# A vision tower with routed experts: up-projections from rounded splits, two adds in flight, other groups in the last norm, later embedding turns

## The chip, the cores and the metric

One core of one Trainium2 chip runs the whole kernel in one launch. The time is that of the device in microseconds for one execution; the median of three runs is given. Engines: PE is TensorE (PEld its weight loads), ACT ScalarE, DVE VectorE, POOL GpSimd, SP SyncE, which only issues transfers here.

## The reference, cut to what matters

64 images of 3 x 128 x 128 give 64 tokens each, 4096 in all, of width 192, all in float32.

```python
x = einsum(patches, patch_w) + patch_b; x = layernorm(x, g, b) + position      # embedding
x = ff(x); x = windows(x) + identity; x = ff(x) + x                            # tower
h = layernorm(h + grouped_attention(h))
scores = softmax(h @ gate_w.T); topw, topi = top_k(scores, 2)                  # 16 experts, 2 per token
y = sum over chosen e of w_e * (silu(h @ w1[e].T) * (h @ w3[e].T)) @ w2[e].T   # inner width 512
z = (silu(h @ sw1.T) * (h @ sw3.T)) @ sw2.T                                    # shared expert, width 1024
h = layernorm(h + y + z)
```

## The kernel before, in words

Each engine has one hand-written program, ordered by semaphores. A `Signal` counts items: `done(j)` is the count after item j, `recycled(j)` the count at which item j may reuse its buffer. `Fori` loops are hardware loops.

**Embedding.** Eight tiles of 512 tokens (`embed_mm`, L663: 6 blocks of 128 pixels, 4 blocks of tokens). VectorE adds the bias and normalises (`embed_norm`, from L1560), GpSimd multiplies and adds (L2065, L2068), TensorE turns the tokens (`embed_tr`, L672), ScalarE copies them. TensorE's order is products of tile t+1, turns of tile t, so the turns wait for GpSimd. Between its tiles VectorE makes rounded splits of tile 0 (L519 to L531, after tile 4) and of the feed-forward weights (L1577 after tile 5, two more after tile 6). SP loads patches two tiles ahead, into two buffers (L574).

**Rounded splits.** In the feed-forward and in the shared expert a float32 operand is held as a high part, rounded to fp32r, and a low part, the rest; a product is then high x high, high x low and low x high, each one fp32r instruction.

**Routed experts.** Sorted by expert, the token rows and their padding fill 79 tiles (`ET`) of 128 rows in the tensor `sorted_rows`; `emap` holds the expert of each tile. Twelve experts' weights are loaded during the shared expert; the last four (`LATE`) go where the shared weights lay, once these are used (L1507, on ScalarE's queue); `need`, read by `weights_at`, says whether a tile needs them. One expert's columns are w1 (512), w3 (512), a block of 512 that holds the last 64 rows of w1 on the upper 64 partitions and those of w3 on the lower 64, and w2. Per tile j TensorE does `ex_main` for g = 0 and 1 (L1136, float32, 128 rows x 512 columns), between them the turns of tile j-1's hidden rows (L1151) and of tile j+1's rows (L1126, L1127), then `ex_rest` (the tails, 64 rows each, L1144) and the down projection of tile j-1 (L1158). ScalarE copies the turned hidden rows (L1486), the turned rows (L1479 to L1481) and the tail block (L1474) and does SiLU (L1491); VectorE multiplies (L1986) and scales the rows by their gates (L1995). GpSimd adds the scaled rows into `acc_rows` in HBM with an indirect DMA (L2222), and waits until it has landed before the next, as two tiles can hold the same token. SP loads the rows of a tile four tiles ahead (L628).

**Last norm.** When all adds have landed SP loads `acc_rows` in eight tiles; VectorE does the statistics (L2010, L2016) and factors of the tiles of a group (`FIN_GROUPS`), ScalarE normalises 192 columns an instruction (L1525), VectorE those of the last tile (L2039), and SP stores tile by tile (L644).

## Time and profile before

| | |
|---|---|
| median of 3 runs | 1344.25 us (1343.95 to 1344.47) |
| the profiled execution, its own time | 1342.76 us |
| its span, first to last instruction | 1340.8 us |
| TensorE busy | 1230.4 us, 92% |
| VectorE, ScalarE, GpSimd busy | 584.3 (44%), 581.6 (43%), 447.0 us (33%) |
| mean granted clock of TensorE | 0.973 |

Busy time is the union of an engine's instructions. A record of TensorE lasts longer than the step to the next one, since matmuls are pipelined; a float32 matmul leaves two records, an fp32r one leaves one. "Idle before, releaser" is the time in which an engine had nothing running, and what ended it.

### The profile page before, as it was taken

The numbers are of one execution on the slowest core, as the hardware profiler recorded it, in microseconds if no ns is written. First come the engines' busy times: TensorE is split into PE (matmuls) and PEld (weight loads), VectorE is DVE, ScalarE is ACT, GpSimd is POOL, SyncE is SP. The second block draws the span as 40 slices with busy tenths as digits, with TensorE's granted clock in tenths as the row PEclk, the third lists the DMA queues.
The fourth block names the chain that finished last, engine by engine and source line by source line (L and its number), as shares of the span: only waits on it lengthen the run. The fifth ranks groups of instructions, "written<-read, shape, count | busy, mean of one in ns | idle before, by whom it ended". The sixth has DMA issues, their size and how long they took to land.

```text
span 1340.8 us, 22051 instructions
## 1 busy us (share of the span) xinstructions
PE 1230.4 (92%) x7266; PEld 925.0 (69%) x7266; DVE 584.3 (44%) x1483; ACT 581.6 (43%) x1180; POOL 447.0 (33%) x383
## 2 busy tenths in 40 slices
PE   5989997899997999999799999999999999999980
PEld 5977886566665888888787888885555555555550
DVE  3574553556565565667646222232222222222224
ACT  0205553565654555444543222214444444444433
POOL 1343443553622336122033774001333323333330
PEclk9989998899999999999899999999999999999995
DMA  9391000000002000000000755205222222222226
GB/s 313 120 277 40 1 1 0 1 2 1 0 1 72 17 1 1 1 1 1 1 1 12 266 197 131 87 24 180 42 42 40 42 40 42 42 41 40 39 24 191
DMA packets 55983, 79.66 MB, mean 59 GB/s; under 512 B 5696, under 2 KB 50016, under 8 KB 52704
## 3 DMA queue, kind: packets, MB, share of 16 engines
q1 hardware_dynamic: 38752, 56.58, 13.6%
q0 software_dynamic: 14624, 14.36, 7.2%
q10 hardware_dynamic: 2528, 7.62, 1.8%
q8 instruction: 56, 0.92, 0.3%
q14 instruction: 23, 0.19, 0.0%
HBM read 50.03 MB, written 28.51 MB: 59 GB/s over the span
## 4 chain that ended last, share of the span: by engine, by line
PE 63%; DVE 6%; issue 6%; ACT 4%; DMA 1%; POOL 1%; ACTq 0%; SPq 0%; DVEq 0%; POOLq 0%
PE PS L1079 10%; PE PS L1136 10%; PE PS L1158 9%; PE PS L1144 6%; PE PS L1090 6%; PE PS L721 4%; PE PS L1151 3%; PE PS L733 3%; PE PS L736 2%; PE PS L784 1%; PE PS L774 1%; ACT mem L1290 1%; PE PS L802 1%; PE PS L823 1%; ACT mem L1525 1%
## 5 line engine op out<-in xcount | busy, mean ns | idle before, releaser
L2222 POOL DMA_INDIRECT acc_rows<-mem x79 | 123.1, 1558 | 360.6 <-DVE mem L1995 160.8
L1986 DVE TENSOR_TENSOR mem<-mem,PS 128x512 f32<-128x512 f32 x79 | 54.3, 688 | 286.4 <-ACT mem L1491 286.4
L1136 PE MATMUL PS<-mem 128*128 x316 | 161.8, 593 | 0.9 <-ACT mem L1481 0.9
L1079 PE MATMUL PS<-rows_split,shared_split 128*128 128x512 f32 x640 | 162.2, 402 | 0.0
L1158 PEld LDWEIGHTS PS<-mem 128*128 128x128 f32 x632 | 100.5, 189 | 60.1 <-issue 60.1
L1079 PEld LDWEIGHTS PS<-rows_split,shared_split 128*128 128x128 f32 x640 | 118.4, 188 | 21.6
L721 PE MATMUL PS<-x_split,ff_split 128*128 128x512 f32 x480 | 127.3, 396 | 2.2 <-issue 2.2
L1621 DVE TENSOR_TENSOR ff_inner<-mem,ff_inner 128x512 fp32r<-128x512 f32 x96 | 80.0, 833 | 104.8 <-ACT ff_inner L1255 104.6
L1158 PE MATMUL PS<-mem 128*128 x632 | 123.8, 339 | 0.8 <-ACT mem L1486 0.8
L1486 ACT COPY mem<-PS 128x512 f32<-128x512 f32 x79 | 46.3, 586 | 169.6 <-PE PS L1151 169.6
L1252 ACT ACTIVATE mem<-PS,mem 128x512 f32<-128x512 f32 x96 | 66.2, 690 | 95.3 <-PE PS L721 94.2
L721 PEld LDWEIGHTS PS<-x_split,ff_split 128*128 128x128 f32 x480 | 89.8, 188 | 24.0 <-issue 2.9
L1090 PE MATMUL PS<-mem 128*128 128x192 f32 x512 | 93.1, 326 | 5.2 <-POOL mem L2191 5.2
L1090 PEld LDWEIGHTS PS<-mem 128*128 128x128 f32 x512 | 85.7, 189 | 10.7 <-POOL mem L2191 6.6
L1449 ACT ACTIVATE mem<-PS 128x512 f32<-128x512 f32 x64 | 38.3, 599 | 121.9 <-PE PS L1079 121.8
L1144 PE MATMUL PS<-mem 64*128 64x512 f32 x316 | 89.2, 641 | 0.0
L733 PE MATMUL PS<-ff_inner,ff_split 128*128 128x512 f32 x288 | 82.2, 394 | 1.4 <-DVE ff_inner L1621 1.4
L663 PE MATMUL PS<-mem 128*128 128x192 f32 x384 | 69.1, 344 | 8.6 <-DMA mem<-in_patches 8.6
L1946 DVE TENSOR_TENSOR mem<-mem,PS 128x512 f32<-128x512 f32 x48 | 33.0, 688 | 100.0 <-PE PS L1079 93.5
L663 PEld LDWEIGHTS PS<-mem 128*128 128x128 f32 x384 | 67.9, 204 | 8.6 <-issue 8.6
L2206 POOL DMA_INDIRECT sorted_rows<-mem x64 | 61.8, 966 | 23.3 <-issue 18.6
L1151 PEld LDWEIGHTS PS<-mem 128*128 128x128 f32 x316 | 39.3, 141 | 42.9 <-issue 40.6
(297 smaller groups left out, 2201.8 us busy)
## 6 DMA issues: line engine op xcount, KB each, us to landing
mem<-in_experts SPq DMA_DIRECT2D x12, 1152.0 KB, 9.6
mem<-in_patches SPq DMA_DIRECT2D x8, 1536.0 KB, 7.3
sorted_rows<-mem SPq DMA_DIRECT2D x1, 7742.0 KB, 31.7
mem<-sorted_rows SPq DMA_DIRECT2D x79, 98.0 KB, 1.9
mem<-in_experts ACTq DMA_DIRECT2D x4, 1152.0 KB, 9.4
acc_rows<-mem SPq DMA_DIRECT2D x8, 384.0 KB, 3.0
mem<-acc_rows SPq DMA_DIRECT2D x8, 384.0 KB, 7.0
out_dram<-mem SPq DMA_DIRECT2D x8, 384.0 KB, 2.6
```

Source lines behind the costliest of these rows:

```text
L663: mm = pe.matmul(PS[:, 2 * b + j // 2, D * (j % 2):D * (j % 2) + D], patches[:, b, k, P * j:P * j + P], wpatch[:, k, :], start=k == 0, sto ...
L721: mm = pe.matmul(PS[:, up_bank(n), :], ff1s[:, w, P * m:P * m + P], s["xs"][:, t % 2, x, :], start=i == 0, stop=i == 4)
L733: pe.matmul(PS[:, 2 * b, :], w2[:, m, part, :], inner[:, half, :], start=m == 0 and i == 0, stop=m == FC - 1 and i == 2)
L1079: mm = pe.matmul(PS[:, 2 + 2 * (m % 2) + g, :], shs[:, w, g, P * m:P * m + P], sx[:, b, x, :], start=i == 0, stop=i == 4)
L1090: mm = pe.matmul(PS[:, 6 + j // 2, D * (j % 2):D * (j % 2) + D], gg[:, m % 2, P * j:P * j + P], shw2[:, m, :], start=m == 0 and j % 2 == 0 ...
L1136: pe.matmul(PS[:, 2 * g + b, :], exT[:, b, 0, :], mem[:, bass.ds(w + MI * g, MI)], start=True, stop=False)
L1144: pe.matmul(PS[:, 2 * g + b, :], exT[tail, b, 1, :], ew[tail, b, :], start=False, stop=True).then_inc((e_h1, e_h3)[g].sem, 1)
L1151: tr = pe.transpose(PS[:, 5, P * q:P * q + P], eg[:, b, P * q:P * q + P], ident)
L1158: mm = pe.matmul(PS[:, 6 + b, 0:D], egT[:, b, P * q:P * q + P], mem[:, bass.ds(w + 3 * MI + D * q, D)], start=q == 0, stop=q == MI // P - 1)
L1252: act.activation(s["hid"][:, n % 2, :], up, ACT.Gelu_apprx_tanh, bias=bias)
L1621: dve.tensor_tensor(inner[:, 1, :], s["hid"][:, n % 2, :], plain(inner[:, 0, :]), ALU.subtract)\
L2222: pool.indirect_dma_start(ACC, bass.IndirectOffsetOnAxis(ap=tokidx[:, b:b + 1], axis=0), ey[:, b, :], None, compute_op=ALU.add).then_inc(e ...
```

## The change

Four edits. (1) For each expert tile ScalarE copies 1536 weight columns to fp32r (`ex_split_high`), VectorE subtracts to get the low part (`ex_split_low`), both two tiles ahead; the turned rows are split in the same way (`ex_turned`, `ex_low_rows`), their last 64 columns being loaded twice, by a second transfer, so that they are turned to both halves of the partitions at once. `ex_main` becomes three fp32r matmuls for each g, `ex_rest` six of 64 rows. The turn of tile 0 and its splits are put in front of the last down projection and the last sum of the shared expert. The last four experts are loaded from SP's queue, the last store of the shared result from ScalarE's; `HEAD` is 8 instead of 4. (2) GpSimd waits for the add before the last, and for the last one only where the table `order` says so: its entry counts all adds before where a tile begins a new expert or holds no tokens, and one fewer else. (3) `FIN_GROUPS` becomes 2, 3 and 3 tiles, and VectorE normalises tiles 6 and 7. (4) `embed_tr(t - 2)` follows `embed_mm(t)`, unrolled over all tiles, and the first patches are loaded in two halves.

```diff
-        FIN_GROUPS = ((0, 1, 2), (3, 4, 5), (6, 7))
+        FIN_GROUPS, FIN_ACT = ((0, 1), (2, 3, 4), (5, 6, 7)), 6
...
-        HEAD = 4
+        HEAD, EX_FIRST = 8, 0
...
+        def ex_turn_bank(j):
+            return 0 if j is EX_FIRST else 4
...
-            load_patches(0, 0)
+            for n, done in enumerate((patch_half, patch_in[0])):
+                sp.dma_start(patches[:, 0, :, 2 * P * n:2 * P * n + 2 * P], d["patches"][0:1]
+                             .rearrange("o p c n -> (o p) c n")[:, :, 2 * P * n:2 * P * n + 2 * P]).then_inc(done, 16)
...
+            def rows_in(row, b):
+                for at, cols in ((0, slice(0, D)), (D, slice(DM, D))):
+                    sp.dma_start(xg[:, b, at:at + cols.stop - cols.start], XS[bass.ds(row, P), cols]).then_inc(e_in[b], 16)
...
-                        sp.dma_start(xg[:, b, :], XS[b * P:b * P + P, :]).then_inc(e_in[b], 16)
+                        rows_in(b * P, b)
+                if t == last:
+                    sp.wait_ge(s_dn.sem, s_dn.done(SC * NT - 1))
+                    for e in range(NE - LATE, NE):
+                        sp.dma_start(mem[:, e * EW:(e + 1) * EW], d["experts"][e]).then_inc(lastw_in, 16)
+                    break
...
-                sp.dma_start(xg[:, b, :], XS[bass.ds(j * P, P), :]).then_inc(e_in[b], 16)
+                rows_in(j * P, b)
...
-            def embed_mm(t, b, i):
-                pe.wait_ge(patch_in[b], 16 * (i + 1))
+            def embed_mm(t, b):
+                pe.wait_ge(patch_half if t == 0 else patch_in[b], 16 * (t // 2 + 1))
...
+                    if t == 0 and j == BPT // 2:
+                        pe.wait_ge(patch_in[0], 16)
...
-            embed_mm(0, 0, 0)
-            pe.wait_ge(late_in, 64)
-            with pe.Fori(0, NT // 2 - 1) as i:
-                embed_mm(2 * i + 1, 1, i)
-                embed_tr(2 * i, 0)
-                embed_mm(2 * i + 2, 0, i + 1)
-                embed_tr(2 * i + 1, 1)
-            embed_mm(last, 1, NT // 2 - 1)
+            for t in range(NT):
+                embed_mm(t, t % 2)
+                if t == 1:
+                    pe.wait_ge(late_in, 64)
+                if t >= 2:
+                    embed_tr(t - 2, t % 2)
...
+            def ex_turn(j):
+                bank = ex_turn_bank(j)
+                pe.wait_ge(e_in[j % AHEAD], 32 * (j // AHEAD + 1))
+                pe.wait_ge(e_xl.sem, e_xl.recycled(j))
+                pe.transpose(PS[:, bank, 0:P], xg[:, j % AHEAD, 0:DM], ident)
+                pe.transpose(PS[:, bank, P:2 * P], xg[:, j % AHEAD, DM:2 * DM], ident).then_inc(e_tr.sem, 1)
...
+                if t == last:
+                    pe.wait_ge(s_xt.sem, s_xt.done(last))
+                    ex_turn(EX_FIRST)
...
-            def ex_turn(j):
-                pe.wait_ge(e_in[j % AHEAD], 16 * (j // AHEAD + 1))
-                pe.wait_ge(e_xt.sem, e_xt.recycled(j))
-                pe.transpose(PS[:, 4, 0:P], xg[:, j % AHEAD, 0:DM], ident)
-                pe.transpose(PS[0:DT, 4, P:2 * P], xg[:, j % AHEAD, DM:D], ident).then_inc(e_tr.sem, 1)
...
-            def ex_main(j, b, g, w):
...
+            def ex_main(j, b, g):
...
+                cols = slice(MI * g, MI * g + MI)
...
+                    pe.wait_ge(e_w.sem, e_w.done(j))
+                    pe.wait_ge(e_xl.sem, e_xl.done(j))
...
-                pe.matmul(PS[:, 2 * g + b, :], exT[:, b, 0, :], mem[:, bass.ds(w + MI * g, MI)],
-                          start=True, stop=False)
+                pe.matmul(PS[:, 2 * g + b, :], ex_high[:, b, 0, :], ew[b][:, 0, cols], start=True, stop=False)
+                pe.matmul(PS[:, 2 * g + b, :], ex_low[:, b, 0, :], ew[b][:, 0, cols], start=False, stop=False)
+                if g == 0:
+                    pe.wait_ge(e_wl.sem, e_wl.done(j))
+                pe.matmul(PS[:, 2 * g + b, :], ex_high[:, b, 0, :], ew[b][:, 1, cols], start=False, stop=False)
...
-                pe.wait_ge(e_w.sem, e_w.done(j))
-                for g in range(2):
-                    tail = slice(DT * g, DT * g + DT)
-                    pe.matmul(PS[:, 2 * g + b, :], exT[tail, b, 1, :], ew[tail, b, :],
-                              start=False, stop=True).then_inc((e_h1, e_h3)[g].sem, 1)
+                for s, x in ((0, ex_low), (1, ex_high), (0, ex_high)):
+                    for g in range(2):
+                        tail = slice(DT * g, DT * g + DT)
+                        mm = pe.matmul(PS[:, 2 * g + b, :], x[tail, b, 1, :], ew[b][tail, s, 2 * MI:3 * MI],
+                                       start=False, stop=s == 0 and x is ex_high)
+                        if s == 0 and x is ex_high:
+                            mm.then_inc((e_h1, e_h3)[g].sem, 1)
...
+            def ex_split_high(j, b, met=None):
...
+                w = weights_at(act, j, met)
+                act.wait_ge(e_h3.sem, e_h3.recycled(j))
+                act.copy(ew[b][:, 0, :], mem[:, bass.ds(w, 3 * MI)]).then_inc(e_w.sem, 1)
...
+            def ex_turned(j, b):
+                bank = ex_turn_bank(j)
+                act.wait_ge(e_tr.sem, e_tr.done(j))
+                act.wait_ge(e_h3.sem, e_h3.recycled(j))
+                act.copy(ex_high[:, b, :, :], PS[:, bank, 0:2 * P].rearrange("p (k n) -> p k n", k=2)).then_inc(e_xt.sem, 1)
...
-            def ex_step_act(j, b, met=None, first=False, final=False):
+            def ex_step_act(j, b, met=None, first=False, ahead=2):
...
-                if not final:
+                if ahead:
...
-                    ex_tails(j + 1, 1 - b, met)
...
+                if ahead == 2:
+                    ex_split_high(j + 2, b, met)
...
+            act.wait_ge(scattered, NT)
...
-            act.wait_ge(s_up.sem, s_up.done(SC * NT - 1))
-            ex_tails(0, 0, met_act)
-            ex_turned(0, 0)
+            ex_split_high(EX_FIRST, 0, met_act)
+            ex_turned(EX_FIRST, 0)
+            ex_split_high(1, 1, met_act)
...
-            for e in range(NE - LATE, NE):
-                act.dma_start(mem[:, e * EW:(e + 1) * EW], d["experts"][e]).then_inc(lastw_in, 16)
-            for j in range(HEAD):
+            act.dma_start(ACC[last * TT:TOK, :].rearrange("(j p) n -> p j n", p=P), zo).then_inc(s_acc, 16)
+            for j in range(HEAD - 2):
...
-            with act.Fori(HEAD // 2, (ET - 1) // 2) as i:
+            with act.Fori(HEAD // 2 - 1, (ET - 3) // 2) as i:
...
-            ex_step_act(ET - 1, 0, final=True)
+            ex_step_act(ET - 3, 0)
+            ex_step_act(ET - 2, 1, ahead=1)
+            ex_step_act(ET - 1, 0, ahead=0)
...
+            def ex_split_low(j, b, w):
+                dve.wait_ge(e_w.sem, e_w.done(j))
+                dve.tensor_tensor(ew[b][:, 1, :], mem[:, bass.ds(w, 3 * MI)], plain(ew[b][:, 0, :]), ALU.subtract)\
+                    .then_inc(e_wl.sem, 1)
...
+            def ex_low_rows(j, b):
+                bank = ex_turn_bank(j)
+                dve.wait_ge(e_xt.sem, e_xt.done(j))
+                dve.tensor_tensor(ex_low[:, b, :, :], PS[:, bank, 0:2 * P].rearrange("p (k n) -> p k n", k=2),
+                                  plain(ex_high[:, b, :, :]), ALU.subtract).then_inc(e_xl.sem, 1)
...
+                if t == last:
+                    dve.wait_ge(r_done, 1)
+                    ex_split_low(EX_FIRST, 0, weights_at(dve, EX_FIRST))
+                    ex_low_rows(EX_FIRST, 0)
...
+            ch(dve.tensor_scalar(order, c("tiles"), -1.0, None, ALU.add))
+            ch(dve.tensor_tensor(order_new[:, 1:ET], all_ends[:, 1:ET], all_ends[:, 0:ET - 1], ALU.not_equal))
+            ch(dve.tensor_scalar(order_new[:, 0:1], c("tiles")[:, 0:1], 0.0, None, ALU.is_equal))
...
+            ch(dve.tensor_scalar(order, order, 1, None, ALU.arith_shift_right))
+            ch(dve.tensor_scalar(all_ends, all_ends, float(NE), None, ALU.is_equal))
...
+            ch(dve.tensor_copy(order_f, order))
+            ch(dve.tensor_tensor(order_new, order_new, all_ends, ALU.max))
+            ch.join()
+            ch(dve.tensor_tensor(order_f, order_f, order_new, ALU.add))
+            ch.join()
+            ch(dve.tensor_scalar(order, order_f, 16.0, None, ALU.mult))
...
-            ex_hidden(0, 0)
-            with dve.Fori(0, (ET - 1) // 2) as i:
-                ex_hidden(2 * i + 1, 1)
-                ex_rows(2 * i, 0)
-                ex_hidden(2 * i + 2, 0)
-                ex_rows(2 * i + 1, 1)
+            def ex_step_dve(j, b, first=False, ahead=2):
+                if ahead:
+                    ex_low_rows(j + 1, 1 - b)
+                w = weights_at(dve, j + 2) if ahead == 2 else None
+                ex_hidden(j, b)
+                if not first:
+                    ex_rows(j - 1, 1 - b)
+                if ahead == 2:
+                    ex_split_low(j + 2, b, w)
...
+            ex_split_low(1, 1, weights_at(dve, 1))
+            ex_step_dve(0, 0, first=True)
+            with dve.Fori(0, (ET - 3) // 2) as i:
+                ex_step_dve(2 * i + 1, 1)
+                ex_step_dve(2 * i + 2, 0)
+            ex_step_dve(ET - 2, 1, ahead=1)
+            ex_step_dve(ET - 1, 0, ahead=0)
             ex_rows(ET - 1, 0)
...
-            for j in range(BPT):
-                n = BPT * last + j
-                dve.tensor_scalar(fout[:, last, j, :], fin[:, last, j, :], fmv[:, n, 0:1], frstd[:, n:n + 1],
+            for n in range(BPT * FIN_ACT, NB):
+                t, j = divmod(n, BPT)
+                dve.tensor_scalar(fout[:, t, j, :], fin[:, t, j, :], fmv[:, n, 0:1], frstd[:, n:n + 1],
...
-            def ex_add(j, b):
+            pool.wait_ge(gates_ready, GATE_STEPS)
...
+            def ex_landed(b, adds):
...
+                if adds is not None:
+                    pool.wait_ge(e_acc[b], 16 * adds)
+                pool.sem_inc(e_added.sem, 1)
...
+            def ex_add(j, b, others):
...
+                if others is not None:
+                    pool.wait_ge(e_acc[1 - b], others)
+                    pool.sem_inc(met_pool, 1)
...
-            def ex_landed(b, i):
...
-                pool.wait_ge(e_acc[b], 16 * (i + 1))
-                pool.sem_inc(e_added.sem, 1)
...
-            with pool.Fori(0, ET // 2) as i:
-                for b in range(2):
-                    ex_add(2 * i + b, b)
-                    ex_landed(b, i)
-            ex_add(ET - 1, 0)
-            ex_landed(0, ET // 2)
+            def others_landed(j):
+                return pool.value_load(order[0:1, bass.ds(j, 1)], min_val=16, max_val=16 * ET)
...
+            ex_landed(0, None)
+            ex_add(0, 0, None)
+            ex_landed(1, None)
+            ex_add(1, 1, 16)
+            ex_landed(0, 1)
+            ex_add(2, 0, 16)
+            with pool.Fori(1, ET // 2) as i:
+                for b in (1, 0):
+                    j = 2 * i + 2 - b
+                    ex_landed(b, i + 1 - b)
+                    ex_add(j, b, others_landed(j))
+            ex_landed(1, ET // 2)
+            ex_landed(0, ET // 2 + 1)
```

Left out of it: where the buffers lie, the names of the semaphores, and functions that only move.

## Rows read from the trace of the kernel before

**Rows 1.** Busy time by stage: length, PE, PEld, DVE, ACT, POOL, clock, DMA
```profile
1000.00:1290.00 290.00, 290.00 (x1294) 169.42 (x1293) 72.25 (x236) 139.62 (x354) 91.84 (x59) 1.00 0.28 40
```

**Rows 2.** Timeline of one expert tile on PE: start, length, line
```profile
1098.86 1.02 PE L1136 MATMUL PS<-mem 128*128 x2
...
1101.32 1.13 PE L1144 MATMUL PS<-mem 64*128 64x512 f32 x4
1102.38 1.57 PE L1158 MATMUL PS<-mem 128*128 x8
1103.79 1.02 PE L1136 MATMUL PS<-mem 128*128 x2
```

**Rows 3.** Timeline of the embedding, PE, DVE and POOL
```profile
34.75 9.94 PE L663 MATMUL PS<-mem 128*128 128x192 f32 x48
...
44.73 1.02 DVE L1560 TENSOR_TENSOR mem<-PS,mem 128x384 f32<-128x384 f32 x2 [8.35 <-PE PS L663]
...
53.40 1.02 DVE L1560 TENSOR_TENSOR mem<-PS,mem 128x384 f32<-128x384 f32 x2 [2.36 <-PE PS L663]
...
63.88 1.02 DVE L1560 TENSOR_TENSOR mem<-PS,mem 128x384 f32<-128x384 f32 x2 [4.18 <-PE PS L663]
...
70.12 0.42 DVE L519 CAST x_split<-mem 128x512 fp32r<-128x512 f32 x1
...
75.78 1.02 DVE L1560 TENSOR_TENSOR mem<-PS,mem 128x384 f32<-128x384 f32 x2
...
99.22 1.02 DVE L1560 TENSOR_TENSOR mem<-PS,mem 128x384 f32<-128x384 f32 x2 [7.05 <-PE PS L663]
...
107.50 1.83 POOL L2068 TENSOR_TENSOR mem<-mem 128x768 f32<-128x768 f32 x1
...
110.68 0.27 PE L672 MATMUL PS<-mem 128*128 128x128 f32 x1
```

**Rows 4.** Timeline of the last two adds, POOL
```profile
1302.31 1.56 POOL L2222 DMA_INDIRECT acc_rows<-mem  x1 [3.15 <-DVE mem L1995]
1306.89 1.56 POOL L2222 DMA_INDIRECT acc_rows<-mem  x1 [3.02 <-DMA acc_rows<-mem]
```

**Rows 5.** Timeline of the last norm, DVE and ACT
```profile
1317.92 1.14 DVE L2010 BATCH_NORM_STATS2 mem<-mem 128x6 f32<-128x192 f32 x4 [1.66 <-DMA mem<-acc_rows]
...
1324.17 12.37 ACT L1525 ACTIVATE mem<-mem 128x192 f32<-128x192 f32 x28 [22.02 <-DVE mem L2033]
...
1331.77 1.24 DVE L2039 TENSOR_SCALAR mem<-mem 128x192 f32<-128x192 f32 x4
```

**Rows 6.** Groups by line, 1000 to 1290: busy us, mean ns
```profile
L1136 PE MATMUL PS<-mem 128*128 x236 | 120.7, 593 | 0.0
```

**Rows 7.** The chain of waits, shared expert: start, us, what
```profile
891.36 2.28 PE PS L1079 x10
```

**Rows 8.** Stretch inside the tails, L1144 alone: PE, PEld, clock, DMA
```profile
1101.40:1101.60 0.20, 0.20 (x2) 0.20 (x4) 1.00 0.00 0
```

**Rows 9.** Three single lines: durations min/median/max in ns
```profile
L1226 ACT CAST ff_split<-mem x1: 1474/1474/1474, 57.0 to 57.0; 128x1536 fp32r<-128x1536 f32 x1
...
L1577 DVE TENSOR_TENSOR ff_split<-mem,ff_split x1: 1756/1756/1756, 82.0 to 82.0; 128x1536 fp32r<-128x1536 f32 x1
...
L1786 DVE TENSOR_TENSOR mem<-PS,mem x8: 423/425/425, 550.1 to 651.0; 128x256 f32<-128x256 f32 x8
```

**Rows 10.** The adds, L2222: from issue to landing
```profile
DMA to landing us min/median/max: 3.4/3.5/5.3
```

**Rows 11.** Timeline around 112, POOL and DVE
```profile
111.76 1.26 POOL L526 TENSOR_TENSOR x_split<-mem,x_split 128x512 fp32r<-128x512 f32 x1
...
111.83 1.74 DVE L1621 TENSOR_TENSOR ff_inner<-mem,ff_inner 128x512 fp32r<-128x512 f32 x1 [6.29 <-ACT ff_inner L1255]
```

**Rows 12.** Loads of expert rows, L628: from issue to landing
```profile
DMA to landing us min/median/max: 1.8/1.9/13.6
```

**Rows 13.** Patches issued at 18.2, L574: from issue to landing
```profile
DMA to landing us min/median/max: 12.9/12.9/12.9
```

More of the change, by code:

```diff
@@ L326, in build @@
         need_f, need = work(ET), work(ET).bitcast(I32)
+        all_ends, order_f, order_new, order = work(ET), need_f, work(ET), work(ET).bitcast(I32)
         up3 = work(TT)
[L329 removed]
+        ex_high = Region(work.at - TT, CONSTS).rounded("ex_x_high", 2 * 2 * P, b=2, k=2)
         work = Region(H2, SHWORK)
[L331 to L332 removed]
+        xg = work(AHEAD * 2 * DM, b=AHEAD)
+        ew = [work.rounded("ex_weights0", 2 * 3 * MI, s=2)]
+        esil, eg = work(2 * MI, b=2), work(2 * MI, b=2)
+        work = Region(SHWORK, SHWORK + 6 * TT + BPT * D + 4 * TT)
+        ew.append(work.rounded("ex_weights1", 2 * 3 * MI, s=2))
+        assert work.at == SHWORK + 6 * TT
+        ex_low = work.rounded("ex_x_low", 2 * 2 * P, b=2, k=2)
+        work.at = SHWORK + 6 * TT + BPT * D
+        egT = work(2 * MI, b=2)
         ey = work(2 * D, b=2)
         egate = work(2)
[L335 to L338 removed]
         work = Region(0, SHW)
@@ L1467, in _ @@
                 sh_tile_act(t, t % 2, t < last)
-            def ex_tails(j, b, met=None):
-                w = weights_at(act, j, met)
-                act.wait_ge(e_h3.sem, e_h3.recycled(j))
-                act.copy(ew[:, b, :], mem[:, bass.ds(w + 2 * MI, MI)]).then_inc(e_w.sem, 1)
-            def ex_turned(j, b):
-                act.wait_ge(e_tr.sem, e_tr.done(j))
-                act.wait_ge(e_h3.sem, e_h3.recycled(j))
-                act.copy(exT[:, b, 0, :], PS[:, 4, 0:P])
-                act.copy(exT[0:DT, b, 1, :], PS[0:DT, 4, P:2 * P])
-                act.copy(exT[DT:P, b, 1, :], PS[0:DT, 4, P:2 * P]).then_inc(e_xt.sem, 1)
             def ex_hidden_turned(j, b):
@@ L1520, in _ @@
                 for t in tiles:
-                    if t == last:
+                    if t >= FIN_ACT:
                         continue
@@ L2044, in _ @@
         def _(pool):
-            for s in (em_mul, em_tok, ffs[0]["x"], ffs[1]["x"], w_y, w_kb, g_x, e_added):
+            for s in (em_mul, em_tok, ffs[0]["x"], ffs[1]["x"], w_y, w_kb, g_x):
                 s.start(pool)
```

41 lines of the change are left out of this document (17 added, 24 removed).

## The prediction

> **What bounds the kernel now.** First the busy time by stage: in the stretch of the expert loop shown TensorE is busy in all of its 290 us, at the full granted clock, while VectorE is busy in 72 and ScalarE in 140 [rows 1]. Then the timeline of one expert tile on TensorE: the first up-projection product of tile after tile starts 4.93 us apart (1098.86, 1103.79), and between them its instructions follow each other without a wait [rows 2]. So the 79 expert tiles, nearly 30% of the span, cost what TensorE needs for one of them. A gain there has to come off TensorE, and counts 79 times.
>
> The embedding stage is another matter. There TensorE stands still behind each tile's normalisation and the multiply and add on GpSimd, because the turns of a tile stand between the products of its successors; the products of the last tile end as VectorE can start on them at 99.22, and the last turn runs at 110.68 [rows 3]. The end of the kernel is a chain of its own: adds, statistics, factors, 28 normalising instructions on ScalarE [rows 4, 5].
>
> **The up-projections: TensorE.** Now a tile has two full-height products in plain float32. Each is two records of 512 columns; two records last 1.02 from first start to last end and one alone 0.59, so a record costs 0.43 and a product 0.85 [rows 2, 6]. In rounded form a product of 512 columns costs 0.228 (ten in 2.28) [rows 7]. Three of those in place of one: 0.68, a saving of 0.17, twice: 0.34. The two half-height tails (64 rows each) are four float32 records between 1101.32 and 1102.38 [rows 2]. Four in sequence would need 1.71; they take 1.06, and a cut through their middle shows two in flight all the time [rows 8]. So the upper and the lower half of the array work side by side: two steps of 0.43, and 0.2 around them where the shape of the array changes. After the change there are six tails, alternating between the halves. Bounds: side by side, three steps of 0.228 = 0.68 (saves 0.17); one after the other, six steps = 1.37 (costs 0.51). I take side by side, since the float32 tails on the same halves do it; no row shows it for rounded operands. The transposes and the down projection stay (the tail's transpose grows from 64 to 128 stationary columns, and 128 columns stream in both). TensorE's tile: 4.93 - 0.34 - 0.17 = 4.42, a gain of 0.51.
>
> **The same, on the engines that pay for it.** ScalarE has 139.6/59 = 2.37 us a tile now [rows 1]. The high half of 1536 weight columns is a cast of 1.47 [rows 9]; even with nothing credited for the tail copy and the three small copies that it replaces, 3.84 is below 4.42. VectorE has 72.25/59 = 1.22 now; the low half is a subtraction of 1.76, the low half of the rows one from PSUM of 256 columns, 0.42 [rows 9]: 3.40. Both are hidden by TensorE, by 0.6 and 1.0. Order matters as much. Call T the end of a tile's last tail. Then SiLU ends at T+0.7, the high split of the tile after next at T+2.2, VectorE's hidden product at T+1.4 and its scaled rows (they wait for the down projection) at T+2.0, the low split at T+3.95, the low rows at T+4.4. TensorE wants these at T+5.9. So 1.5 us of slack: hidden, unless VectorE slips by more each tile.
>
> **Adds.** One add now starts 4.58 after the one before, 3.5 to land and some 1.0 until GpSimd starts the next [rows 4, 10]; at 4.42 a tile, such a chain would set the pace. The change keeps two in flight inside an expert. Then an add needs about 1.56 to issue, 0.2 for the signal, 0.75 for VectorE's rows and 0.8 to start: 3.3, under 4.42. The reference's own routing of these inputs fills 74 tiles of 79, with 15 changes of expert and 5 empty tiles, so some 20 adds still wait. Each slips by 0 to 0.3, mostly near the end, where experts have one or two tiles: +1.
>
> VectorE's low split reads two operands in SBUF. Rows show what that does: a subtraction of 512 columns that began 0.07 after a GpSimd subtraction lasted 1.74, until GpSimd was done and its own 0.7 had passed [rows 11]. The Trainium skill, SBUF — State Buffer, section Who interferes with whom, has it as a lock: a VectorE instruction with two SBUF inputs and a GpSimd instruction that reads SBUF exclude each other, and the one issued first goes on; the trace agrees for arithmetic, and for an indirect DMA's issue no row shows it. Here the low split starts at T+2.2 and the add at about T+2.85, so GpSimd would be the one to wait, until T+3.95. That costs the adds 1.1 and they have 1.1 left, so my value is 0; the worse end is a rival below.
>
> **Start of the expert stage.** Part of tile 0's work moves ahead of the last down projection, and two splits move in front of the first product, on VectorE also ahead of the last sum of the shared expert; I take 0, within -2 and +2. The last four experts move to SP's queue, and the rows of tiles 4 to 7 queue behind 4.6 MB there. A row load that met that transfer now took 13.6 us [rows 12]; from 911 the data comes in at about 925, when the turn of tile 4 is due (T of tile 0 is near 914, plus 2 x 4.42 + 2.7): +1. Two loads of rows per tile instead of one are issued four tiles ahead and cost nothing.
>
> Sum of the expert stage: 78 x 0.51 = 39.8, less 1 and 1: 37.8.
>
> **Embedding.** Tile 2's products can start once tile 1's are done (near 25) and its patches are in. Those were issued at 18.2 and took 12.9, so they landed at 31.1 while the queues were full [rows 13]; the first half-load lets tile 0 start and end some 2 us earlier, and so this load. I take 29.5 (28.5 to 31.1), against 34.75 [rows 3]. The products take 9.94 as there, after the idle stretch; then a tile of products and turns takes 8.67 (44.73 to 53.40), with no wait for GpSimd. Tile 4 is on VectorE at 57.5. From there VectorE is the limit: normalisation 6.24 (63.88 to 70.12), tile 0's split 5.66 (to 75.78), tile 5 6.24, the low split of the first weights 1.76, tile 6 6.24, two further splits 1.3: tile 7 starts at 84.9, against 99.22. The rest of the chain (tokens 10.1 later, last turn 1.4 after) is as before: a gain of 14, with ends 12 and 17. The gate table's additional small steps on VectorE, before the last shared tile, are some eight of 0.2, inside a gap of nearly 2: 0.
>
> **Last norm.** The first factors wait for 12 blocks of statistics now and for 8 then, but the steps between them still wait for tile 2's load, which came at 1317.9 [rows 5]: ScalarE starts near 1322 instead of 1324.2. It has 24 instructions instead of 28 at 0.44, with a short wait for the second group; VectorE does two tiles at 0.3 a block beside it [rows 5]. End 2 earlier (1 to 3).
>
> **Sum.** 14 + 37.8 + 2 = 53.8. The profiled execution took 1342.8 (its span 1340.8, 2 around it): 1289.0; against the median of 1344.25, 1.5 higher, 1290.4. I forecast 1290.
>
> **Rivals.**
> 1. The tails run one after the other. Then a tile costs 5.10, the expert stage 78 x 0.17 = 13 more than now, less the 16 from both ends, plus the 2 of the adds and loads: 1343. For it: no rounded product on half the array is in the trace. Against: the float32 tails on the same halves do run side by side [rows 8]. 8%.
> 2. The adds or VectorE set the pace, at 4.6 to 4.75: the gain is 0.18 to 0.33 a tile, 1304 to 1315. For it: an add that can slip by 1.1 only, landing times up to 5.3, and rows loads of 256-byte pieces beside them [rows 10]. The Trainium skill, DMA: Bandwidth & Descriptors, section Specifications, asks for 512 bytes or more a piece, as below that the engine reads before it writes; no row shows a load of such pieces here. 15%.
> 3. Slower: VectorE's low split is blocked as in [rows 11]. It decides where VectorE's 3.40 becomes more than 5.14 (4.93 plus 16/78), that is from a split of 3.5 us. If the subtraction is stretched as the blocked one was, 1.74 for 0.69, it lasts 4.4 and a tile takes 6.1: 78 x 1.1 = 86 slower, less 16: 1414. If instead it waits once a tile for an add's issue of 1.56 [rows 4], VectorE's tile is 4.96: 78 x 0.03 more than now, less 16, some 1331. Against: only one such instruction a tile, and it starts ahead of the add. 4% and 3%. The second of these is what the lock of the Trainium skill named above gives with GpSimd first.
> 4. The embedding gains next to nothing, since patches land late again for each tile: 1290 + 12 = 1302. 2%.
>
> **Chances and range.** The forecast's own case has 0.68: embedding 12 to 17, tile gain 0.42 to 0.60, ends: 1280 to 1300. Rival 2 takes the range up to 1314; what lies above (rivals 1 and 3) is 0.15, below 1277 some 0.04. Within 0.2% (2.7 us, about what a measurement of this kernel can tell from no change) lies most of rival 1. Faster 0.90, same 0.05, slower 0.05.
>
> **What the profile will show.** Up-projection records of 0.39 in place of 0.59, six half-height records in 0.9 per tile, tile to tile 4.42; a low split of 1.76 on VectorE, and GpSimd's add issue longer than 1.56 if the lock holds; the wait in front of the third product none; turns of the embedding without a wait for GpSimd, and the last at 96 to 97; ScalarE's last norm from about 1270. I am wrong if the tails take 1.5, if VectorE fills the tile, or if TensorE waits for the rows' low half.

## The result, and the profile after

The changed kernel took 1310.56 us (median of 4, 1308.12 to 1311.50) against 1344.1 (1343.48 to 1344.47): ratio 0.9752, 95% interval 0.9738 to 0.9767. Faster, by 33.5 us where 53.8 were forecast. The 20 us between are the subject of what follows. The profiled execution took 1308.12, its span 1306.3, against a span of 1340.8 before. All times here are of executions at the usual granted clock; one of experiment 3's six, 1428.45 with a lower one, is left out.

**The expert loop.** The stretch of [rows 1], then one tile on TensorE as in [rows 2]:

```profile
1000.00:1290.00 290.00, 269.04 (x1577) 209.07 (x1576) 207.70 (x422) 176.82 (x244) 145.41 (x63) 0.97 0.36 58
```

```profile
1102.79 0.53 PE L1163 MATMUL PS<-ex_weights,ex_x_high 128*128 128x512 f32 x1
1103.16 0.39 PE L1164 MATMUL PS<-ex_weights,ex_x_low 128*128 128x512 f32 x1
1103.39 0.39 PE L1167 MATMUL PS<-ex_weights,ex_x_high 128*128 128x512 f32 x1
...
1105.05 0.50 PE L1174 MATMUL PS<-ex_weights,ex_x_low 64*128 64x512 f32 x2
1105.39 0.63 PE L1174 MATMUL PS<-ex_weights,ex_x_high 64*128 64x512 f32 x4
1105.96 1.57 PE L1190 MATMUL PS<-mem 128*128 x8
1107.23 0.53 PE L1163 MATMUL PS<-ex_weights,ex_x_high 128*128 128x512 f32 x1
```

From tile to tile it is 4.44 (1102.79, 1107.23), forecast 4.42. Each of the new full-height products steps by 0.23, and the six half-height tails lie between 1105.05 and 1106.02: 0.97 in all, so two at a time. In the first row the loop now ends inside the window (TensorE's last instruction starts at 1268.25), which is why TensorE shows 269 and not 290. From the fifth tile to the last the first product of every tile follows that of the tile before by 4.43 or 4.44, so nothing holds TensorE up while the loop runs.

**Who waits for whom on the way.** The low split on VectorE, the add on GpSimd that falls beside it, and the add's line over the whole stage (second block: shortest, median and longest in ns, then what ended GpSimd's idle time and how often):

```profile
1103.96 1.76 DVE L1989 TENSOR_TENSOR ex_weights<-mem,ex_weights 128x1536 fp32r<-128x1536 f32 x1 [0.31 <-ACT ex_weights L1472]
...
1104.53 2.62 POOL L2302 DMA_INDIRECT acc_rows<-mem  x1 [1.73 <-DMA acc_rows<-mem]
```

```profile
L2302 POOL DMA_INDIRECT acc_rows<-mem x79: 1550/2619/2862, 927.0 to 1273.6; - x79
its engine sat idle before it (us, times) until:
  DMA acc_rows<-mem: 152.8, 74
  DVE mem L2053: 109.0, 4
```

The subtraction keeps its 1.76; the add's issue, 1.56 in [rows 4], has a median of 2.62. Here it ends 1.43 after the subtraction's end (1105.72), nearly the whole length of an issue: GpSimd, which started second, waited. The same trace holds the opposite case. The last three adds have no subtraction beside them and take 1.55, and one that began when a subtraction had 0.38 left (1092.12, the subtraction from 1090.74) took 1.81 and again ended 1.43 after it.

**The start of the stage** has a stall that the kernel before does not have:

```profile
912.10 0.43 ACTq L1536 DMA_DIRECT2D acc_rows<-mem  x1
...
919.15 0.68 DVE L2044 TENSOR_TENSOR mem<-mem,PS 128x512 f32<-128x512 f32 x1
...
925.38 0.15 DVE L2049 COPY mem<-mem 128x1 f32 x1 [5.55 <-POOLq L2294]
...
926.97 2.36 POOL L2302 DMA_INDIRECT acc_rows<-mem  x1 [103.64 <-DVE mem L2053]
...
928.39 0.47 PE L1163 MATMUL PS<-ex_weights,ex_x_high 128*128 128x512 f32 x1 [4.24 <-DVE ex_x_low L1995]
...
930.09 0.78 PE L1163 MATMUL PS<-ex_weights,ex_x_high 128*128 128x512 f32 x1
```

The granted clock of TensorE, the column ahead of the last two, a little behind it:

```profile
930.00:932.00 2.00, 2.00 (x8) 1.25 (x8) 1.36 (x2) 0.86 (x2) 0.00 (x0) 0.50 0.52 80
```

**The embedding and what follows it** (compare [rows 3]): products of tiles 0 to 2, VectorE on tile 7, turns of tile 6, the grouped attention's products of merged weights (L723, L727; in the kernel before they lay between 102.94 and 108.25), the first ten feed-forward products, GpSimd's last step for tile 7, and that tile's turns.

```profile
8.92 10.83 PE L685 MATMUL PS<-mem 128*128 128x192 f32 x48 [8.92 <-DMA mem<-in_patches]
20.54 8.07 PE L685 MATMUL PS<-mem 128*128 128x192 f32 x48 [0.79 <-DMA mem<-in_patches]
31.65 9.72 PE L685 MATMUL PS<-mem 128*128 128x192 f32 x48 [3.04 <-DMA mem<-in_patches]
...
87.91 1.01 DVE L1591 TENSOR_TENSOR mem<-PS,mem 128x384 f32<-128x384 f32 x2
...
91.60 0.47 PE L694 MATMUL PS<-mem 128*128 128x128 f32 x1 [4.03 <-POOL mem L2137]
...
93.36 1.78 PE L723 MATMUL PS<-mem 128*128 128x192 f32 x4
...
97.03 1.80 POOL L2137 TENSOR_TENSOR mem<-mem 128x768 f32<-128x768 f32 x1
...
102.52 4.52 PE L741 MATMUL PS<-x_split,ff_split 128*128 128x512 f32 x10
106.88 0.27 PE L694 MATMUL PS<-mem 128*128 128x128 f32 x1
```

Busy time over that stretch and a later one, before and then after, with the granted clock again ahead of the last two columns:

```profile
90.00:112.00 22.00, 20.77 (x106) 17.13 (x105) 8.14 (x32) 7.33 (x21) 10.97 (x8) 0.92 0.73 209
400.00:440.00 40.00, 32.43 (x270) 21.26 (x269) 20.11 (x36) 19.57 (x39) 9.28 (x11) 0.96 0.25 73
```

```profile
90.00:112.00 22.00, 19.20 (x63) 13.95 (x64) 6.12 (x24) 7.95 (x13) 9.35 (x8) 0.62 0.47 133
400.00:440.00 40.00, 33.37 (x239) 22.11 (x237) 18.01 (x31) 18.12 (x36) 10.51 (x12) 0.87 0.24 73
```

**The end.** The last two adds as in [rows 4], then ScalarE's normalising and SP's first load as in [rows 5]:

```profile
1269.24 1.55 POOL L2302 DMA_INDIRECT acc_rows<-mem  x1 [2.77 <-DMA acc_rows<-mem]
1273.59 1.55 POOL L2302 DMA_INDIRECT acc_rows<-mem  x1 [2.79 <-DMA acc_rows<-mem]
...
1277.19 7.10 SPq L659 DMA_DIRECT2D mem<-acc_rows  x8
...
1288.61 3.61 ACT L1556 ACTIVATE mem<-mem 128x192 f32<-128x192 f32 x8 [20.51 <-DVE mem L2102]
1293.69 7.12 ACT L1556 ACTIVATE mem<-mem 128x192 f32<-128x192 f32 x16 [1.47 <-DVE mem L2102]
```

**The difference of the two spans, 34.5, stage by stage.** Each line is a difference of two stretches, one of each trace.

| stretch | before | after | gain | forecast |
|---|---|---|---|---|
| start to the first expert product | 911.65 | 911.36 | 0.3 | 14 |
| of which: start to the turns of tile 7 | 110.68 | 106.88 | 3.8 | 14 |
| first expert product to the last down projection | 390.6 | 356.9 | 33.7 | 37.8, with the next line |
| last down projection to the load of the sums | 8.2 | 8.9 | -0.8 | |
| load of the sums to the end | 30.35 | 29.1 | 1.2 | 2 |

Of the 19 us by which the spans miss the forecast, nearly 14 are the embedding's, 5 the expert stage's and 1 the last norm's. Single traces differ, though: the changed kernel and experiments 1, 3 and 4 run the same products up to the first expert product, and it starts at 910.9 to 913.2 in them, the turns of tile 7 at 106.9 to 108.9; in experiment 5, which differs up to there by one subtraction on VectorE, the two are at 908.0 and 105.6. So the first row says that the embedding's gain is gone, and not that exactly 0.3 of it is left.

### The profile page after: what moved, and what is told of

The parts are those of the page before. It is cut to its first block, busy times and chain, and to the rows that moved or that the text cites. A ratio compares the mean times of both kernels' runs of the same rounds, so it can differ in the third digit from the quotient of the medians.

```text
span 1306.3 us, 23677 instructions
## 1 busy us (share of the span) xinstructions
PE 1199.4 (92%) x7582; PEld 973.9 (75%) x7582; DVE 752.3 (58%) x1655; ACT 623.5 (48%) x1018; POOL 509.5 (39%) x384
## 4 chain that ended last, share of the span: by engine, by line
PE 56%; DMA 7%; issue 6%; DVE 6%; ACT 4%; POOL 1%; DVEq 0%; ACTq 0%; POOLq 0%; SPq 0%
PE PS L1099 10%; PE PS L1190 7%; DMA acc_rows<-mem 6%; PE PS L1110 6%; PE PS L1174 4%; PE PS L741 4%; PE PS L753 3%; PE PS L1163 2%; PE PS L1164 2%; PE PS L1167 2%; PE PS L1183 2%; PE PS L756 2%; PE PS L804 1%; PE PS L794 1%; ACT mem L1319 1%
## 5 line engine op out<-in xcount | busy, mean ns | idle before, releaser
L2302 POOL DMA_INDIRECT acc_rows<-mem x79 | 186.4, 2360 | 265.4 <-DMA acc_rows<-mem 152.8
L1989 DVE TENSOR_TENSOR ex_weights<-mem,ex_weights 128x1536 fp32r<-128x1536 f32 x79 | 138.9, 1758 | 30.5 <-ACT ex_weights L1472 30.5
L1190 PE MATMUL PS<-mem 128*128 x632 | 123.8, 339 | 0.8 <-ACT mem L1514 0.8
L1472 ACT CAST ex_weights<-mem 128x1536 fp32r x79 | 116.8, 1479 | 14.8 <-issue 4.5
L1190 PEld LDWEIGHTS PS<-mem 128*128 128x128 f32 x632 | 100.5, 189 | 29.9 <-issue 29.9
L1490 ACT ACTIVATE mem<-PS 128x512 f32<-128x512 f32 x64 | 38.3, 599 | 122.2 <-PE PS L1099 122.0
L1110 PEld LDWEIGHTS PS<-mem 128*128 128x128 f32 x512 | 85.6, 189 | 11.0 <-POOL mem L2260 6.6
L1163 PE MATMUL PS<-ex_weights,ex_x_high 128*128 128x512 f32 x158 | 79.5, 503 | 6.0 <-DVE ex_x_low L1995 4.2
L1519 ACT ACTIVATE mem<-PS 128x512 f32<-128x512 f32 x79 | 47.2, 597 | 77.5 <-PE PS L1174 77.5
L685 PEld LDWEIGHTS PS<-mem 128*128 128x128 f32 x384 | 66.7, 201 | 13.3 <-issue 12.2
```

Source lines behind the costliest of these rows:

```text
L685: mm = pe.matmul(PS[:, 2 * b + j // 2, D * (j % 2):D * (j % 2) + D], patches[:, b, k, P * j:P * j + P], wpatch[:, k, :], start=k == 0, sto ...
L1110: mm = pe.matmul(PS[:, 6 + j // 2, D * (j % 2):D * (j % 2) + D], gg[:, m % 2, P * j:P * j + P], shw2[:, m, :], start=m == 0 and j % 2 == 0 ...
L1163: pe.matmul(PS[:, 2 * g + b, :], ex_high[:, b, 0, :], ew[b][:, 0, cols], start=True, stop=False)
L1190: mm = pe.matmul(PS[:, 6 + b, 0:D], egT[:, b, P * q:P * q + P], mem[:, bass.ds(w + 3 * MI + D * q, D)], start=q == 0, stop=q == MI // P - 1)
L1472: act.copy(ew[b][:, 0, :], mem[:, bass.ds(w, 3 * MI)]).then_inc(e_w.sem, 1)
L1989: dve.tensor_tensor(ew[b][:, 1, :], mem[:, bass.ds(w, 3 * MI)], plain(ew[b][:, 0, :]), ALU.subtract)\
```

## The experiments

Ratios are to the kernel before, run on the same chip. Where no other is named, an edit is made to the changed kernel, and its time is to be held against 1310.56.

**1. The count of landed adds, started early.** In the changed kernel `e_added`, by which VectorE knows that it may reuse an add's buffers, no longer gets its first two counts at the kernel's start but by `ex_landed(b, None)` on GpSimd, behind its wait for all stores to `acc_rows`. The last of these is issued at 912.10 and took 13.07 to land. The experiment puts the counts back to the start.

```diff
-            for s in (em_mul, em_tok, ffs[0]["x"], ffs[1]["x"], w_y, w_kb, g_x):
+            for s in (em_mul, em_tok, ffs[0]["x"], ffs[1]["x"], w_y, w_kb, g_x, e_added):
...
-            ex_landed(0, None)
...
-            ex_landed(1, None)
```

> The changed kernel, but the count that lets VectorE write its first two scaled rows is given by GpSimd at the start of the kernel, as in the kernel before, and not after its wait for the last store of the shared result. Theory 1: that moved count alone makes VectorE stand for 5.5 us at 920 and TensorE for 4.2, followed by a stretch at half clock; without it 4 to 7 us less than the changed kernel, near 1305. Rival: the first add still cannot start before the store has landed at 925, so VectorE waits for the landing of add 0 at its third tile instead, and the gain is 0 to 2 us.

1305.63 (1303.80 to 1306.83), ratio 0.9713 [0.9699, 0.9727]: 4.9 less. First expert product to last down projection takes 352.4 instead of 356.9, though the store lands as late as before (the first add starts at 926.84). So theory 1 holds. The rival is there in small: VectorE now waits 2.58 at its third scaled rows (932.33), and TensorE 1.07 behind that, where the changed kernel had 5.55 and 4.24.

**2. The embedding as before**: the old order of turns (shown) and the first patches in one load (as in 7).

```diff
-            for t in range(NT):
+            embed_mm(0, 0)
+            pe.wait_ge(late_in, 64)
+            for t in range(1, NT):
                 embed_mm(t, t % 2)
-                if t == 1:
-                    pe.wait_ge(late_in, 64)
-                if t >= 2:
-                    embed_tr(t - 2, t % 2)
+                if t < last:
+                    embed_tr(t - 1, (t - 1) % 2)
```

> The changed kernel with the embedding of the kernel before: tile t turned behind the products of t + 1, first patches in one load. Theory 1 (the earlier start of the towers is mostly spent at half clock and on late patches): 0.3 to 3.8 us slower than the changed kernel. Rival, the prediction's own term: 12 to 17 us slower.

1311.36 (1309.77 to 1312.16), 0.9755 [0.9742, 0.9768]: 0.8 above the changed kernel, less than the two intervals can tell apart. Its first expert product is at 913.5, against 910.9 to 913.2 in the traces with the new embedding. So the embedding's edit is worth 0 to 2 us and not 14. That 913.5 also lies 1.8 behind the one trace of the kernel before, which is no more than traces of one program differ by.

**3. One add in flight**: `ex_add(j)`, then the wait for it, for every tile.

```diff
+            with pool.Fori(0, ET // 2) as i:
+                for b in range(2):
+                    ex_add(2 * i + b, b, None)
+                    landed(b, 16 * (i + 1))
+            ex_add(ET - 1, 0, None)
+            landed(0, 16 * (ET // 2 + 1))
```

> The changed kernel with one add in flight: GpSimd waits for each add to land before the next. Theory 1: an issue that waits for VectorE's subtraction lands about 4.6 us after it started, and the next starts 0.8 later; adds come 4.6 to 5.4 us apart, slower than TensorE's 4.43, so 20 to 60 us slower than the changed kernel. Rival: adds find their gap in VectorE's work by themselves, follow each other at 4.4 to 4.5, and the kernel is within 5 us of the changed one.

1409.81 (1402.60 to 1414.45), 1.0526 [1.0485, 1.0567]: 99 us slower than the changed kernel and slower than the kernel before. More than either view expected. Its adds and VectorE's first step of the scaled rows, over the kernel:

```profile
1103.14 3.10 POOL L2302 DMA_INDIRECT acc_rows<-mem  x1 [2.89 <-DVE mem L2053]
1109.42 2.83 POOL L2302 DMA_INDIRECT acc_rows<-mem  x1 [3.19 <-DVE mem L2053]
1115.33 2.95 POOL L2302 DMA_INDIRECT acc_rows<-mem  x1 [3.08 <-DVE mem L2053]
```

```profile
L2049 DVE COPY mem<-mem 128x1 f32 (+1 forms) x79 | 12.0, 152 | 167.7 <-POOLq L2310 162.1 <-POOLq L2294 5.5
```

The adds are some 6.0 apart, not 4.58. It is a ring: the add's landing frees VectorE's scaled rows, these start the add, and right behind them on VectorE stands the subtraction, which then falls on every issue. It takes a while to close. From the fifth to the 21st tile TensorE keeps its 4.44, while the adds come 4.4 to 4.8 apart and fall behind; from there on every tile takes 5.8 to 6.1.

**4. The old groups of the last norm** (3, 3 and 2 tiles, VectorE only the last).

> The changed kernel with the last norm's groups of before (3, 3, 2 tiles, VectorE normalises one). Theory 1: 1 to 2 us slower than the changed kernel (from the last add's landing to the end 29.2 us after, 30.4 before). Rival: no difference, as the end is the stores' either way.

1311.88 (1311.80 to 1313.93), 0.9768 [0.9754, 0.9782]: 1.3 slower, which the intervals alone would not tell from nothing. The trace does: from the load of the sums (1279.49) to the end (1310.0) it takes 30.5, against 29.1 in the changed kernel and 30.35 in the kernel before.

**5. No low half of the expert weights.** Left out: the subtraction of 1536 columns on VectorE, and the three products that use its result (two full-height, one pair of tails). The rest of the low terms stays.

```diff
-                dve.wait_ge(e_w.sem, e_w.done(j))
-                dve.tensor_tensor(ew[b][:, 1, :], mem[:, bass.ds(w, 3 * MI)], plain(ew[b][:, 0, :]), ALU.subtract)\
-                    .then_inc(e_wl.sem, 1)
...
-                pe.matmul(PS[:, 2 * g + b, :], ex_high[:, b, 0, :], ew[b][:, 1, cols], start=False, stop=False)
...
-                for s, x in ((0, ex_low), (1, ex_high), (0, ex_high)):
+                for s, x in ((0, ex_low), (0, ex_high)):
```

> The changed kernel without the low part of the expert weights: VectorE's subtraction of 1536 columns and the three products of a tile that use it are left out (two of 512 columns, one pair of half-height ones). Theory 1 (GpSimd's issue of an add waits while VectorE reads two operands from SBUF): the issue falls from 2.6 to 1.56 us for all adds, and the tile from 4.43 to 4.43 - 3 x 0.228 = 3.75 us, so near 1310 - 53 = 1257, up to 1270 where adds that wait for each other now set the pace. Rival: the issue is long for another reason (two adds in the queue, smaller row loads) and stays at 2.4 or more.

1254.44 (1254.00 to 1257.24), 0.9337 [0.932, 0.9353]. Its tiles, and its adds:

```profile
1101.89 0.52 PE L1163 MATMUL PS<-ex_weights,ex_x_high 128*128 128x512 f32 x1
...
1105.63 0.53 PE L1163 MATMUL PS<-ex_weights,ex_x_high 128*128 128x512 f32 x1
```

```profile
L2297 POOL DMA_INDIRECT acc_rows<-mem x79: 1551/1555/1647, 924.8 to 1218.8; - x79
```

The tile is 3.74: 0.70 less, which is three steps of 0.23 (two products and one pair of tails, side by side). And all 79 issues are back at 1.55, with two adds in flight and the row loads in two transfers as before. With the two lengths seen in the changed kernel itself, that leaves the subtraction as what lengthened the issue.

**6. The same with one add in flight** (the edits of 3 and 5 together; the same part is left out as in 5).

> As the kernel without the low split, and with one add in flight. Theory 1 (the 100 us that one add in flight cost came from the subtraction that VectorE starts just before each add's issue): adds follow each other every 4.5 to 4.7 us as in the kernel before, issue 1.56, total 1315 to 1330. Rival: one add in flight costs as much by itself, with VectorE's rows in the chain: over 1380.

1324.30 (1322.86 to 1325.14), 0.9846 [0.9831, 0.9861]: 70 above 5, against 99 between 3 and the changed kernel.

```profile
1100.13 1.56 POOL L2297 DMA_INDIRECT acc_rows<-mem  x1 [2.95 <-DVE mem L2048]
...
1123.05 1.55 POOL L2297 DMA_INDIRECT acc_rows<-mem  x1 [2.99 <-DVE mem L2048]
```

Five adds further in 22.9: 4.58 each, the very pace of [rows 4]. With TensorE able to do 3.74, 78 x 0.84 = 66 of the 70. One add in flight sets a pace of 4.58 a tile without the subtraction, and of 6.0 with it once the ring is closed. Theory 1 holds.

**7. The first patches in one load** (`load_patches(0, 0)` as in the kernel before), turns in the new order.

> The changed kernel with the first patches loaded in one transfer again. Theory 1 (two half loads delay all loads behind them, ScalarE's by 2.4 us, and VectorE's start by 7): tile 1 and VectorE start earlier, tile 2's patches still land near 31, so the kernel is 0 to 1.5 us faster. Rival, the prediction's: the half loads bring tile 2 forward, and without them it is 1 to 2 us slower.

1309.20 (1308.86 to 1311.03), 0.9739 [0.9726, 0.9753]: 1.4 below the changed kernel, within the intervals. Tile 2's products start at 30.75 instead of 31.65, and VectorE is on tile 7 at 87.83 instead of 87.91. So the two half-loads bring nothing, and the rival falls.

**8. Three mends**: 1 and 7, and the merged-weight products issued ahead of the turns of tile 6, where TensorE stood still.

```diff
-            embed_tr(last - 1, 0)
-
             pe.wait_ge(pm_copied, 1)
...
             mm.then_inc(pm_made, 1)
+            embed_tr(last - 1, 0)
```

> The changed kernel with three mends: first patches in one load, the count for VectorE's first rows given early, and the products that merge weights put ahead of the turns of embedding tile 6, so that TensorE does not stand for 4 us and then work at half clock. Theory 1: 5 from the count and 4 to 6 from the merge at full clock, 1299 to 1302. Rival: what the embedding gains is given back before the expert stage, as in the changed kernel, and it is at 1304 to 1306.

1302.44 (1301.73 to 1303.82), 0.9687 [0.9674, 0.97]: 3.2 below 1 and just above the range of theory 1, but not by its mechanism. Moving the products did not keep the clock up:

```profile
90.33 1.11 PE L717 MATMUL PS<-mem 128*128 128x192 f32 x4 [1.81 <-ACT mem L1263]
91.38 1.22 PE L721 MATMUL PS<-mem 128*128 128x64 f32 x4
92.53 1.94 PE L717 MATMUL PS<-mem 128*128 128x192 f32 x4
```

Four products of 192 columns take 1.11 and then 1.94. Four of 64 columns take 1.22, where the kernel before needs 0.80. These products wait for copies on ScalarE (L1263), so TensorE still stands for 1.81, and the granted clock falls at 91.5. It stays at the lower level for 13.6 us, where it is 17.1 in the changed kernel.

**9. TensorE kept busy.** 38 turns of the identity matrix in the 4.03 in which TensorE stood ahead of the turns of tile 6, which then overwrite their result.

```diff
+            pe.wait_ge(em_xt.sem, em_xt.recycled(last - 1))
+            for _ in range(38):
+                pe.transpose(PS[:, 6, 0:P], ident, ident)
             embed_tr(last - 1, 0)
```

> The changed kernel with 38 turns of the identity matrix on TensorE, each 0.107 us at full clock, in the 4.03 us in which it stood still ahead of the turns of tile 6 (87.5 to 91.6); their result is overwritten by those turns. Theory A, the half clock that follows that stand is what spends the embedding's gain: the merge products take 5.3 instead of 9.2 and the first ten feed-forward products 2.6 instead of 4.5, the turns of tile 7 start near 101 instead of 106.88, and some 3 to 6 us of that are left at the end: 1305 to 1308 against 1310.56. Theory B, the gain is handed back later whatever the embedding does, since the half clock then falls on a later stage: the turns start near 101, the first expert product within 1 of 911.4, and the time stays within 2 of 1310.6.

1304.12 (1296.88 to 1305.81), 0.9696 [0.9672, 0.9721]: 6.4 less, for work that computes nothing.

```profile
87.98 4.31 PE L717 MATMUL PS<-mem 128*128 128x128 f32 x38
...
93.14 1.01 PE L726 MATMUL PS<-mem 128*128 128x192 f32 x4
...
96.58 1.32 PE L726 MATMUL PS<-mem 128*128 128x192 f32 x4
97.83 1.30 PE L730 MATMUL PS<-mem 128*128 128x64 f32 x4
99.06 4.63 PE L744 MATMUL PS<-x_split,ff_split 128*128 128x512 f32 x10
103.49 0.41 PE L694 MATMUL PS<-mem 128*128 128x128 f32 x1
```

```profile
90.00:112.00 22.00, 20.80 (x98) 16.11 (x96) 8.08 (x27) 9.22 (x15) 10.26 (x9) 0.84 0.50 142
```

The lower level is not gone: it lasts from 97.4 to 104.2, where it was there from 89.7 to 106.8, and the granted clock of the stretch is 0.84 instead of 0.62. It falls at 97.4 although TensorE has run without a gap since before 84, so the pause is not all that brings it on. The turns start at 103.49, 2.5 later than theory A had it. The gain stays: the first expert product is at 906.2, against 908.0 to 913.2 in the traces of this order without the filling. Theory B, that later stages take it back whatever the embedding does, falls.

**10. The best version**: 9 with 1 and 7.

> The same filling with the first patches in one load and the count of landed adds started at the kernel's start (the filling against moving the merge products, which gave 1302.44). Theory A: 1298 to 1301. Theory B: 1302 to 1304.

1299.13 (1295.09 to 1300.42), 0.9663 [0.9641, 0.9685]: 11.4 below the changed kernel and 3.3 below 8, inside theory A's 1298 to 1301. The lower level lasts from 97.4 to 100.8 here, and the first expert product is at 905.7.

## Why the prediction was right about the tile and wrong about the embedding

**Tile, 4.93 to 4.42 by 0.51.** Right: 4.44. The choice behind it, tails of the new form side by side, is shown by the rows (0.97 for six) and by experiment 5, where a pair less saves one step and not two; rival 1 is out. 78 x 0.49 = 38.2, and experiment 1, which has the stage nearly without its stall, gives 390.6 - 352.4 = 38.2; that they agree so well is partly luck, as the first five tiles of neither trace keep the pace of the rest.

**VectorE 3.40 and ScalarE below 3.84, hidden.** Right: VectorE's low split lasts 1.76 as read from [rows 9]. Between 935 and 1265 VectorE is busy for 246.07 us and ScalarE for 217.04, which is 3.3 and 2.9 a tile, and every tile keeps its 4.43 or 4.44. Rival 3 is out.

**Adds, 3.3 in an expert and 1 us in all.** Right, in the wait that it counted: the issue is 2.6, since the lock holds for an indirect DMA's issue too. The Trainium skill, SBUF — State Buffer, section Who interferes with whom, says that a VectorE instruction with both inputs in SBUF and a GpSimd instruction that reads SBUF exclude each other and that the first one issued goes on. The traces agree: 2.62 beside the subtraction, 1.55 without it (experiment 5), the subtraction itself unchanged. The wait of 1.1 that the prediction counted fits (2.62 - 1.56 = 1.06), and so does its room: rival 2 did not come about. The end shows what it left: the last add starts 0.7 later after the last down projection. One thing the prediction did not have: from issue to landing an add takes 6.3 in the median, against 3.5 in [rows 10] and in experiment 5. The issue's 1.06 is part of that; the rest stays unexplained. How much rests on the second add in flight, experiment 3 shows.

**Start of the expert stage, 0 within -2 and +2.** This step failed. The prediction weighed moved splits and transfers and left out a moved count: `e_added` lost its early start. (The +1 for rows queued behind the weights did not come: in experiment 1, without the stall, TensorE waits 0.3 for such rows.) VectorE's first scaled rows wait 5.55; behind them stand a low split and the low rows of tile 3 (L1995), for which TensorE waits 4.24, and then it runs for 3.4 us at the lower of its two levels (granted clock 0.50, a product's record 0.78, not 0.47, at 930.09). Experiment 1 prices it at 4.9. It was to be read in the diff: a semaphore taken out of a list of early starts, an increment put behind a wait for a store which took 13.07.

**Embedding, a gain of 14.** This step failed, in three terms.
- Tile 2's products at 29.5: they start at 31.65. Patches once more come late, and the half-loads do not help (experiment 7). Tile 4 is on VectorE at 59.70, not 57.5 (the prediction's own terms, 29.5 + 9.94 + 2 x 8.67, give 56.8). Then tile 6 and two splits take 8.41, not 7.54; the kernel before had them at 6.94 for the tile alone (83.81 to 90.75) where the prediction took 6.24. So tile 7 is on VectorE at 87.91, not 84.9: 3.
- "The rest of the chain is as before", 11.5 from there to the last turns: it takes 19.0. In [rows 3] GpSimd's last step ends at 109.33 and the turns start at 110.68, and the prediction took that for a dependence, though ten feed-forward products fill the time up to the turns there too (108.25, 2.59 long). After the change GpSimd is done at 98.83 and the turns start 8 us later: they stand in TensorE's own queue behind the merged-weight products and ten feed-forward products, which ran while VectorE normalised tile 7 before. At full clock that queue would end near 100.4 (91.6, and 0.9 for the turns of tile 6, 5.3 for the merge and 2.6 for the ten products, each as in the kernel before), against 99.4 by the chain: 1.
- The clock. TensorE stands still for 4.03 ahead of the turns of tile 6, and behind that it runs at 1.2 GHz: 9.2 for the merge and 4.52 for the ten products. 106.88 against 100.4: 6.5, the largest term, and one that the prediction did not have at all. 3, 1 and 6.5 are the 10 us by which the last turns missed. The kernel before had a pause there as well, 3.60 up to 87.37, with the lower level from 86.5 to 93.4; that time was in the rows that the prediction read. After the change it is 17.1 us of the lower level instead of 6.9.

Of the 3.8 that was left, 0.3 arrives at the expert stage. 3.6 is there at the window stage's first product (237.3 against 240.9) and 1.7 at the next feed-forward (424.71 against 426.39); between them the granted clock is 0.96 where it was 0.97, and in 400 to 440 it is 0.87 where it was 0.96. Another 1.4 is gone by the first expert product. Steps as small as these are no more than traces of one program differ by. The kernel before is known from one trace only, in which the mean clock is 0.973, where most of its other executions have 0.968 to 0.970. So where the 3.8 went stays open. In all experiments but 9 (0.96) the clock of 400 to 440 is 0.87 to 0.91, also in experiment 2 with the old embedding, so the new order alone does not explain it. Experiment 9 shows only that a gain made in the embedding is not bound to be lost.

**Last norm, 2.** 1.2 in the trace, 1.3 by experiment 4: the mechanism as told, ScalarE with 24 instructions instead of 28, the size at the low end of its 1 to 3.

**Range and rivals.** 1310.6 lies inside 1277 to 1314, but that is luck: rival 2, slow adds, took the range that far, and it is not what happened. The outcome of rival 4 (embedding gains next to nothing, 1302, 2%) came true together with the stall, and by another cause: late patches are some 2 of its 14 us, the lower clock is 6.5. Its sum is also off, as 1290 and the whole 14 are 1304. A rival for which the prediction knew one cause only got too small a chance.

## What to carry to other kernels

When a change of order gives TensorE a pause, or moves one, price the stretch behind it at the lower clock as well, with all that the engine has queued ahead of the next milestone; filling the pause with work that computes nothing gained 6.4 us here. Ask what else a "dependence" in a timeline could be: the queue of the engine itself starts its next instruction just as well. And each semaphore whose first counts move counts as a moved step: look up what stands ahead of the new place.

## What the runs showed of the hardware

- An indirect DMA's issue on GpSimd (1.55) took up to 3.12 (experiment 3) beside a VectorE subtraction of two SBUF operands, which itself kept its 1.76; in the changed kernel it ended 1.43 after the subtraction. With two adds in flight that was hidden; with one the pace went from 4.58 to 6.0 a tile.
- Six fp32r products on half the array's rows, alternating between the halves, took 0.97 from first start to last end, where six steps of 0.23 in a row would be 1.38; the float32 ones behaved alike [rows 8].
- In the changed kernel TensorE stood for 4.03 up to 91.60, and the granted clock was at the lower of its two levels (1.2 GHz) from 89.7 to 106.8; in the six experiments that keep this order without filling (1, 3 to 7) it was there for 17 us as well. In experiment 8, with a stand of 1.81, it fell 1.2 after the stand's end and stayed for 13.6. After the 4.24 of the expert stage it fell 1.0 after the work had begun again and stayed for 3.4. And in experiment 9 it fell at 97.4 for 6.8, with no gap in TensorE's work since before 84.
